# Attention's probabilities split by a true fp16 rounding, and P times V in three products

## What was changed

P's high half becomes a tile of its own, `pchi`, which holds P rounded to fp16. VectorE clips the two heads of a pair by an instruction each and writes the rounding of head 0; GpSimd writes the rounding of head 1 and then subtracts for each head. TensorE reads `pchi` in place of the view and leaves out the product of low P with low V, so each pair takes 24 matmuls in place of 32.

```diff
--- before.py
+++ after.py
@@ -279,6 +279,7 @@
         qk_parts = [[sb(f"qk_parts{i}_{p}", [P, 2, SEQ], F16, attn1) for p in range(2)] for i in range(RING_QK)]
         v1 = [sb(f"v1_{i}", [P, TPB, HEADS_B, VCOLS_B], F16, attn1) for i in range(2)]
         pclip = [sb(f"pclip{i}", [P, 2, TPB, SEQ], F32, attn1) for i in range(RING_B)]
+        pchi = [sb(f"pchi{i}", [P, 2, TPB, SEQ], F16, attn1) for i in range(RING_B)]
         pclo = [sb(f"pclo{i}", [P, 2, TPB, SEQ], F16, attn1) for i in range(RING_B)]
         rsum = [sb(f"rsum{i}", [P, TPB * 2], F32, attn1) for i in range(2)]
         on = [sb(f"on{i}", [P, TPB, 2, HEADW_B], F32, attn1) for i in range(2)]
@@ -345,6 +346,7 @@
         weights_split, tok_high, tok_split = sem("weights_split"), sem("tok_high"), sem("tok_split")
         proj_full, proj_high, proj_used = sem("proj_full"), sem("proj_high"), sem("proj_used")
         s_full, s_exp, s_clip, s_low = sem("s_full"), sem("s_exp"), sem("s_clip"), sem("s_low")
+        s_round = [sem(f"s_round{r}") for r in range(2)]
         o_full, o_norm, oT_full, oT_out = sem("o_full"), sem("o_norm"), sem("oT_full"), sem("oT_out")
         out_full, out_used = sem("out_full"), sem("out_used")
         ld_f1, right_clear = sem("ld_f1"), sem("right_clear")
@@ -402,10 +404,6 @@
 
             bank = BANK_O[0] if b == 0 else BANK_O[1 - half]
             return ps[0:ROWT * MROWS * HALF, bank, 0:SEQ // 2].bitcast(BF16)
-
-        def clip_hi_of(m):
-
-            return pclip[m % RING_B][:].bitcast(BF16).rearrange("p r n (t two) -> p r n t two", two=2)[:, :, :, :, 1]
 
         def proj_bank(n):
 
@@ -651,8 +649,14 @@
 
             def step(b, par, first, last):
                 for m in range(PAIRS_B):
-                    pool.wait_ge(s_clip, b * PAIRS_B + (m + 1))
-                    nc.gpsimd.tensor_tensor(pclo[m % RING_B][:], pclip[m % RING_B][:], clip_hi_of(m), ALU.subtract).then_inc(s_low, 1)
+                    n = b * PAIRS_B + (m + 1)
+                    whole, high, low = pclip[m % RING_B], pchi[m % RING_B], pclo[m % RING_B]
+                    pool.wait_ge(s_clip, 2 * n)
+                    nc.gpsimd.tensor_copy(high[:, 1], whole[:, 1]).then_inc(s_round[1], 1)
+                    pool.wait_ge(s_round[0], n)
+                    nc.gpsimd.tensor_tensor(low[:, 0], whole[:, 0], high[:, 0], ALU.subtract)
+                    pool.wait_ge(s_round[1], n)
+                    nc.gpsimd.tensor_tensor(low[:, 1], whole[:, 1], high[:, 1], ALU.subtract).then_inc(s_low, 1)
 
             batch_pairs(step)
 
@@ -1006,10 +1010,9 @@
                         at, v = (2 * t + r) * HEADC_B, v1[par][:, :, 2 * m + r, :]
                         whole, width = ps[:, 4, at:at + HEADC_B], ps[:, 4, at:at + HEADW_B]
                         for nt in range(TPB):
-                            high, low = clip_hi_of(m)[:, r, nt, P * t:P * t + P], pclo[m % RING_B][:, r, nt, P * t:P * t + P]
+                            high, low = pchi[m % RING_B][:, r, nt, P * t:P * t + P], pclo[m % RING_B][:, r, nt, P * t:P * t + P]
                             nc.tensor.matmul(whole, high, v[:, nt, 0:HEADC_B], start=nt == 0, stop=False)
                             nc.tensor.matmul(width, high, v[:, nt, VLOW_B:VCOLS_B], start=False, stop=False)
-                            nc.tensor.matmul(width, low, v[:, nt, VLOW_B:VCOLS_B], start=False, stop=False)
                             mm = nc.tensor.matmul(whole, low, v[:, nt, 0:HEADC_B], start=False, stop=nt == TPB - 1)
                 mm.then_inc(o_full, 1)
 
@@ -1631,7 +1634,11 @@
                 for m in range(PAIRS_B):
 
                     dve.wait_ge(s_exp, b * PAIRS_B + (m + 1))
-                    nc.vector.tensor_scalar(pclip[m % RING_B][:], pclip[m % RING_B][:], low, high, ALU.max, ALU.min).then_inc(s_clip, 1)
+                    for r in range(2):
+                        head = pclip[m % RING_B][:, r]
+                        nc.vector.tensor_scalar(head, head, low, high, ALU.max, ALU.min).then_inc(s_clip, 1)
+                    dve.wait_ge(s_clip, 2 * (b * PAIRS_B + m) + 1)
+                    nc.vector.tensor_copy(pchi[m % RING_B][:, 0], pclip[m % RING_B][:, 0]).then_inc(s_round[0], 1)
                     if m == 1 and not last:
                         split_tokens(b + 1, 1 - par)
                     for i, (what, j, ahead) in enumerate(jobs_with(m, last)):
```

## The computation

```python
    def _L1_xattn_ref(latents, context, ln_l_w, ln_l_b, ln_c_w, ln_c_b, Wq, Wkv, Wo, bo):
        ...
        scale = D ** (-0.5)
        attn = jnp.einsum('bhnd,bhsd->bhns', q, k) * scale
        attn = jnp.clip(attn, -11.0, 11.0)
        attn = jax.nn.softmax(attn, axis=-1)
        out = jnp.einsum('bhns,bhsd->bhnd', attn, v)
        out = out.transpose(0, 2, 1, 3).reshape(b, n, INNER)
        return out @ Wo + bo
```

## Where the time went without the edit

| | before |
|---|---|
| median of three runs | 593.42 us |
| profiled execution: time, span | 599.02 us, 596.8 us |
| TensorE matmul busy | 519.5 us (87%) |
| VectorE busy | 437.2 us (73%) |
| ScalarE busy | 346.9 us (58%) |
| GpSimd busy | 203.2 us (34%) |

### Profiler output for the unedited kernel

One profiled execution on the slowest core, in us unless ns is written; L12 is line 12 of the kernel. 1 busy time (PEld: TensorE's weight loads), 2 busy tenths in 40 slices (PEclk: granted clock), 3 DMA queues, 4 the chain that ended last, 5 costly groups with the idle time before them and its releaser, 6 DMA issues.

```text
span 596.8 us, 15751 instructions
## 1 busy us (share of the span) xinstructions
PE 519.5 (87%) x6554; PEld 320.6 (54%) x6554; DVE 437.2 (73%) x1005; ACT 346.9 (58%) x628; POOL 203.2 (34%) x174
## 2 busy tenths in 40 slices
PE   4575999999999998779886899999999999998684
PEld 2332123323322322329883577787878787886581
DVE  7587779999999994756865866667676767657544
ACT  2335568888877879543314765757475757554330
POOL 4289001013033011320000564646464636465050
PEclk9788579999999999889997999999999999999767
DMA  6322323244334000080001000000000000000002
GB/s 180 100 54 66 90 51 84 65 107 122 102 90 105 3 3 3 25 258 1 2 2 35 19 4 19 3 19 13 9 20 3 2 2 2 2 2 3 0 1 70
DMA packets 38670, 26.01 MB, mean 44 GB/s; under 512 B 5848, under 2 KB 35400, under 8 KB 38600
## 3 DMA queue, kind: packets, MB, share of 16 engines
q1 hardware_dynamic: 36688, 24.12, 14.9%
q10 hardware_dynamic: 1912, 0.89, 0.6%
HBM read 15.20 MB, written 7.34 MB: 38 GB/s over the span
## 4 chain that ended last, share of the span: by engine, by line
PE 57%; DVE 24%; ACT 9%; issue 4%; POOL 4%; ACTq 1%; DMA 1%; DVEq 0%
DVE nmax L1410 9%; PE ps L992 7%; PE ps L972 6%; PE ps L1032 5%; ACT pexp L1189 4%; PE ps L782 4%; PE ps L729 4%; PE ps L759 4%; PE ps L978 3%; PE ps L1010 2%; PE ps L1011 2%; PE ps L951 2%; PE ps L1012 2%; PE ps L1023 2%; PE ps L1013 2%
## 5 line engine op out<-in xcount | busy, mean ns | idle before, releaser
L1410 DVE TENSOR_REDUCE nmax<-ps 128x2 f32<-128x512 f32 x256 | 160.1, 685 | 16.2 <-PE ps L729 14.4
L655 POOL TENSOR_TENSOR pclo<-pclip 128x1024 f16<-128x1024 f32 x64 | 123.9, 1936 | 114.7 <-DVE pclip L1634 114.7
L1189 ACT ACTIVATE pexp<-ps 128x512 f32<-128x512 f32 x256 | 139.1, 597 | 36.5 <-PE ps L759 33.5
L782 PE MATMUL ps<-pexp,vp 128*18 128x256 f32 x1024 | 84.2, 404 | 0.6 <-ACT mT L1132 0.4
L1634 DVE TENSOR_SCALAR pclip<-pclip 128x1024 f32<-128x1024 f32 x64 | 47.7, 746 | 46.4 <-ACT pclip L1309 46.0
L1309 ACT ACTIVATE pclip<-ps 128x1024 f32<-128x1024 f32 x64 | 65.6, 1025 | 15.8 <-PE ps L992 12.7
L729 PE MATMUL ps<-kaug,qaug 64*128 64x256 bf16 x512 | 54.0, 292 | 18.2 <-DVE nmax L1410 13.3
L1010 PE MATMUL ps<-v,pclip 128*128 128x65 f16 x512 | 67.1, 193 | 3.1 <-DVE on L1606 3.1
L1011 PE MATMUL ps<-v,pclip 128*128 128x64 f16 x512 | 67.3, 195 | 0.0
L1013 PE MATMUL ps<-v,pclo 128*128 128x65 f16 x512 | 67.1, 193 | 0.0
L1012 PE MATMUL ps<-v,pclo 128*128 128x64 f16 x512 | 67.0, 192 | 0.0
(11 more groups left out here) (246 smaller groups left out, 969.7 us busy)
## 6 DMA issues: line engine op xcount, KB each, us to landing
qk_dram<-parts SPq DMA_DIRECT2D x90, 64.0 KB, 2.1
qaug<-qk_dram SPq DMA_DIRECT2D x32, 96.0 KB
kaug<-qk_dram SPq DMA_DIRECT2D x30, 96.0 KB
w<-in_L_ffn_w SPq DMA_DIRECT2D x1, 2048.0 KB, 8.4
wstage<-in_L_xattn_Wkv SPq DMA_DIRECT2D x2, 512.0 KB, 4.2
out<-x SPq DMA_DIRECT2D x4, 256.0 KB, 2.3
cx<-in_ctx SPq DMA_DIRECT2D x1, 896.0 KB, 8.4
tok_b<-latT SPq DMA_DIRECT2D x7, 128.0 KB, 2.1
```

The costliest lines, as they stand in the source:

```text
L655: nc.gpsimd.tensor_tensor(pclo[m % RING_B][:], pclip[m % RING_B][:], clip_hi_of(m), ALU.subtract).then_inc(s_low, 1)
L782: mm = nc.tensor.matmul(ps[P // ROWT * r:P // ROWT * r + VPAIR, BANK_O[half], at:at + SEQ], vp[:, first:first + VPAIR], pexp[(2 * g + r // ...
L1189: nc.scalar.activation(pexp[k % PRING][:, r], ps[:, head_bank(2 * (b * B_TILES + k) + r), :].rearrange("p (n t) -> p n t", n=TPB), ACT.Exp ...
L1410: nc.vector.tensor_reduce(nmax[g // HALF][:, :, r, g % HALF], ps[:, max_bank(b * A_TILES + a), :].rearrange("p (t n) -> p t n", t=TPB), AX ...
```

## Measured

The kernel now needs 5.8% more time.

The changed kernel took 628.48 us, the median of four runs (626.64 to 635.24), beside 594.61 us for the kernel before on the same chip: a ratio of 1.058, with a 95% interval of 1.054 to 1.063. The forecast was 603 us, in a range of 583 to 619.

A forecast was written before the change was run, and what follows sets the result against it. The prediction took the SBUF port shared by VectorE and GpSimd, not TensorE, to set the pace: 593.4 us plus 10 (8 us from 1.0 a batch, some for slower half subtractions and handover gaps), about 603, range 583 to 619.

The forecast's parts named there:

- TensorE sets the pace of the loop before: Second attention's loop, kernel before: the matmul unit bounds, busy 28.20 of 28.38 us in one batch, at full clock.
- the fourth product: Low P with low V in the second attention: 1.7 us a batch, leaving it out gives back 13.6 us over eight batches.
- The work of VectorE and GpSimd on SBUF is serial: Each pair of heads: their instructions cannot overlap, so serial work rises from 2.5 us to 2.65 + 0.95 = 3.6 us.
- The rival at 582 us: VectorE's half copy or GpSimd's cast doesn't exclude the other engine; 3.0 to 3.3 us a pair; chance of faster 0.32.
- The two pairs of lag let the backlog run on under the 3.6 us output product: At each batch's output product, VectorE and GpSimd keep working on backlog, so the port, not TensorE, sets the pace.
- The sum: One batch of the loop: eight pairs 28.8 us plus 0.6 us for splitting the tokens, 29.4 us against 28.38 before.
- the split of the tokens: Work in each batch of the second attention's loop, charged 0.6 us on top of the eight pairs.

## Review

### Why the prediction had the direction right and the size wrong

The main cause of the slowdown: VectorE's fast instructions, which read and write the on-chip memory SBUF, and GpSimd's instructions exclude each other for nearly the whole of an instruction, and the change put three of each into every pair of heads in place of one and one. The clips waited for GpSimd's subtractions, and 128 clips took 107.0 us, where they took 48.8 us with GpSimd's instructions cut to 16 of 512 columns. That run, with everything else of the change in place, took 588.9 us in place of 628.5; leaving out VectorE's clips and cast instead brought it to 0.994 of the kernel before. Either engine's added work without the other's is harmless; only the two together cost. With VectorE's three instructions in a form that runs at half the speed but beside GpSimd, and every wait between the engines kept, the kernel took 616.6 us, 12 us less.

Point by point:

- TensorE sets the pace of the loop before, and the fourth product is worth 13.6 us: right. Leaving out that product alone from the kernel before gave 579.3 us, 14.6 us less than the 593.9 beside it. This gain was then lost whole: the changed kernel took 628.5 us without the product and 630.7 us with it, which is no measurable difference.
- The work of VectorE and GpSimd on SBUF is serial, about 3.6 us a pair: right in mechanism and nearly in size. A steady pair took 3.50 us, in which VectorE never idled. That the number is this close is partly luck. The halves of it were estimated at 0.95 us for VectorE and 2.65 us for GpSimd; undisturbed they took 1.01 us (0.67 for the clips, 0.34 for the cast) and 2.79 us, together 3.80, and some 0.3 us of them overlapped, mainly around the two casts. The rival at 582 us, in which a cast or a half copy does not exclude the other engine and TensorE paces again, did not come about.
- "The two pairs of lag let the backlog run on under the 3.6 us output product": this step failed. It took for granted that VectorE and GpSimd would have queued pairs to work on while TensorE multiplies by the output weights, once in each batch. The sum charged eight equal intervals of 3.6 us and 0.6 us for the split of the tokens, 29.4 us a batch. Seven intervals took 24.84 us, split included, where the sum had 25.8; the eighth, at the output product, took 7.23 us where it had 3.6. The batch took 32.07 us. The 2.7 us that were missing, eight times, are 21 of the 25 us between 603 and 628. The rest is spread: the stretch behind the loop alone grew by 3.2 us, and why was not looked into.
- Why no backlog exists: nothing was queued when the product began (the clip before it started 0.03 us after its exp ended), and the next scores stand in TensorE's program behind the product, a product with V, a projection and the transposes, 6.89 us of work in an interval of 7.23, with 0.34 us more in which the transposes wait for VectorE to drain the output's bank. While this goes round, GpSimd is idle for 3.5 us. So the pace changes hands inside a batch: VectorE and GpSimd set it in the steady pairs, TensorE at the output product. That the interval was 6.94 us before, all of it TensorE's work, could have been read from the trace of the kernel before, as the distance of two clips. The change added 0.29 us to it and 3.4 us to the other seven.
- The long interval is not simply the length of the product: with 2 of its 16 matmuls left, the kernel took 623.5 us, 5 us less, and the interval was mostly 6.1 us, since a chain through VectorE's drain, the transposes, the scores and the exp is nearly as long as TensorE's work. Whether another bank for the transposes would shorten it was not tried.

The Trainium skill, page SBUF — State Buffer, section Who interferes with whom, says that VectorE and GpSimd share a pair of SBUF ports that is locked for the whole of an instruction, and that issue order decides who waits. The trace agrees: the second clip ended 0.28 us after the subtraction that it waited for, and the subtraction issued behind a waiting clip was stretched from 1.15 to 1.34 us. It does not agree to the last tenth: some 0.3 us of a pair's instructions overlapped. The same section excepts the form of tensor_scalar that also writes out its accumulator; here too the trace agrees, with 0.68 us for each such instruction beside a running subtraction.

What stays open: how the 30 us split between waits of VectorE and stretches of GpSimd. In the run with VectorE's instructions in the slower form beside GpSimd, VectorE was busy 28.07 us of a batch of 30.71, nearly all of it work of its own, so its 616.6 us hold a cost of slower instructions and can't be read as the change without contention. Whether one clip of both heads in place of two would have waited less was not tried.

### What to carry to other kernels

Work moved to VectorE and GpSimd together is to be summed, not compared: wherever both touch SBUF, add the durations of GpSimd's instructions to those of VectorE's fast SBUF instructions, and set the sum against the time of the pacing engine in the same stage. Here that sum rose from about 2.5 to 3.8 us a pair, of which 3.50 showed. TensorE alone would have needed 2.51 us in such a pair (the distance of two clips where the kernel before only lost the product). The saving was 0.2 us a pair. And when a new engine comes to set the pace of a loop, measure each interval of a period in the old trace: one that the old pacing engine fills with its own work (here 6.94 us) stays as long as it is and is added to the others, unless the trace shows work queued for the new one.

### What was not expected of the hardware

- Two engines that want the same way alternate by instruction, so two half clips waited twice, once for each subtraction: 2.02 us from the first clip's start to the cast, where the two took 0.67 undisturbed. One clip could wait only once, but no run with one clip beside the new GpSimd work was made.
- The exclusion reaches instructions that the change doesn't touch. VectorE's addition into x, with both inputs in SBUF, went from 0.48 us to 1.08 in the interval shown, and the split of the tokens from 0.68 to 1.09 us.
- With the output product cut, TensorE stood idle for 2.3 us and then had a granted clock of 0.56, nearer the 1.2 GHz level than the 2.4 GHz one, in the 3 us of the next scores and projections. One batch later, after an idle time of the same length, it stayed at 1.00, so the idle time alone does not settle it. In the changed kernel, with an idle time of 0.3 us at the same place, it stayed at 1.00.
